# Weight scaling moved from GpSimd to ScalarE, and register loads moved one block ahead, in an attention and expert kernel

**Profile.** How to read it: one execution, slowest core, us unless ns; L and a number is a source line. 1 busy time by engine, 2 the same in 40 slices (tenths; PEclk the granted TensorE clock), 3 DMA queues, 4 the chain that set the end, 5 groups by cost and what they waited for, 6 DMA issues and landing times.

```text
span 554.1 us, 9140 instructions
## 1 busy us (share of the span) xinstructions
PE 381.2 (69%) x3252; PEld 263.4 (48%) x3252; DVE 350.1 (63%) x886; ACT 197.2 (36%) x397; POOL 236.5 (43%) x215
## 2 busy tenths in 40 slices
PE   1465988969997886104999999920066585585687
PEld 1344656756675665102666666620023452453555
DVE  5986678757676653864333333307869779769753
ACT  4013434434455354300333333310026245245252
POOL 4959869497765232254697221037042040010000
PEclk9979899999999898656999999975569789798799
DMA  6686473664633000510343122011001000000000
GB/s 225 208 262 226 140 234 127 212 192 152 211 108 120 2 21 20 171 39 17 97 144 100 56 63 60 31 57 55 21 1 38 0 20 1 1 20 1 1 20 20
DMA packets 39675, 48.40 MB, mean 87 GB/s; under 512 B 3056, under 2 KB 31600, under 8 KB 39632
## 3 DMA queue, kind: packets, MB, share of 16 engines
q1 hardware_dynamic: 37760, 42.70, 24.2%
q0 software_dynamic: 1872, 5.11, 3.5%
HBM read 34.31 MB, written 13.50 MB: 86 GB/s over the span
## 4 chain that ended last, share of the span: by engine, by line
PE 40%; DVE 31%; POOL 11%; DMA 6%; issue 5%; ACT 4%; SPq 1%; DVEq 0%; POOLq 0%
POOL we L549 4%; PE dve_b L1432 3%; DMA stage<-in_weights 3%; DVE we L1352 3%; DVE we L1300 3%; DVE nmx L949 2%; PE act_b L1432 2%; POOL we L546 2%; POOL stage L547 2%; DVE work L931 2%; DMA stack_rows<-misc 2%; PE turn_b L1707 2%; PE act_b L1718 2%; PE act_b L1720 2%; PE act_b L1719 2%
## 5 line engine op out<-in xcount | busy, mean ns | idle before, releaser
L949 DVE TENSOR_REDUCE nmx<-dve_b 128x2 bf16<-128x512 f32 (+1 forms) x96 | 59.9, 679 | 4.8 <-PE dve_b L1462 4.5
L1461 PE MATMUL dve_b<-region 128*128 128x128 f16 (+1 forms) x256 | 41.1, 270 | 25.9 <-DVE nmx L949 14.8
L707 ACT ACTIVATE probs<-act_b 128x512 f32<-128x512 f32 x96 | 50.5, 604 | 22.9 <-PE act_b L1491 22.9
L652 POOL TENSOR_TENSOR krstd<-kvar,const 128x2 f32<-128x2 f32 x8 | 5.6, 705 | 117.9 <-DVE kvar L1313 103.3
L549 POOL TENSOR_TENSOR we<-stage,we 128x1024 f16<-128x1024 f32 x24 | 51.0, 2127 | 2.0
L629 POOL DMA_INDIRECT vcols<-token_rows,index x23 | 23.4, 1017 | 53.7 <-PE turn_b L1684 30.2
L1218 DVE TENSOR_TENSOR probs<-turn_b,probs 128x512 f16<-128x512 f32 x23 | 15.9, 691 | 36.0 <-ACT probs L813 36.0
L1461 PEld LDWEIGHTS dve_b<-region 128*128 128x128 f16 x256 | 21.0, 104 | 36.8 <-DVE nmx L949 20.4
L1487 PE MATMUL act_b<-region 128*128 128x256 f16 (+1 forms) x128 | 37.6, 334 | 0.4 <-ACT probs L707 0.4
L1489 PE MATMUL act_b<-nmR,pick 128*128 128x256 bf16 (+1 forms) x256 | 37.8, 250 | 0.0
L546 POOL TENSOR_SCALAR we<-stage 128x1024 f16<-128x1024 f32 x24 | 26.0, 1081 | 22.6 <-DMA stage<-in_weights 22.6
(11 more groups left out here) (245 smaller groups left out, 1119.3 us busy)
## 6 DMA issues: line engine op xcount, KB each, us to landing
stage<-in_weights SPq DMA_DIRECT2D x24, 512.0 KB, 5.0
stage<-in_weights SPq DMA_DIRECT2D x11, 384.0 KB, 3.6
stack_rows<-misc SPq DMA_DIRECT2D x8, 512.0 KB, 3.2
stack_rows<-misc SPq DMA_DIRECT2D x16, 256.0 KB, 3.7
region<-stack_rows SPq DMA_DIRECT2D x16, 256.0 KB, 2.8
region<-stack_rows SPq DMA_DIRECT2D x32, 128.0 KB, 3.2
expert_rows<-probs SPq DMA_DIRECT2D x23, 128.0 KB, 1.9
xres<-in_x SPq DMA_DIRECT2D x4, 256.0 KB, 7.4
```

Source lines behind the costliest of these rows:

```text
L707: act.activation(probs[:, k % 6, :], act_b(name)[:], ACT.Exp, scale=SCORE_DOWN).then_inc(act_used.sem, 1)
L949: dve.tensor_reduce(nmx[h][:, t, h0:h0 + nh], dve_b(name)[:].rearrange("p (h n) -> p h n", h=nh), X, ALU.max, negate=True).then_inc(dve_us ...
L1461: pe.matmul(bank[:, i, :], qbd_[:, hp, ab, t * P:(t + 1) * P], kst_[:, hp, 0:keys], start=(i == 0), stop=False, skip_group_check=True)
```

**Starting point.**

- median of 3 runs: 556.29 us (555.67 to 556.49)
- the profiled execution: 555.89 us, span 554.1 us, mean granted TensorE clock 0.877
- busy PE / PEld / DVE / ACT / POOL: 381.2 / 263.4 / 350.1 / 197.2 / 236.5 us
- chain that ended last: PE 40%, DVE 31%, POOL 11%, DMA 6%, issue 5%, ACT 4%
- attention part, blocks, tail (from the timeline): to about 239 us, 255 to 366 us, then to the end

**Computes.**

```python
x = x + attention(layernorm(x), ctx, ctx)          # 16 heads of 16, causal
h = layernorm(x)
r = h + attention_qkvo(rmsnorm(h, w_ln1))          # Wq, Wk, Wv, Wo
x = x + r + moe(rmsnorm(r, w_ln2))                 # 8 experts, top 2, inner size 512
x = x + wkv(w, u, layernorm(x), ctx)               # a scan over 256 tokens
x = x + ffn(layernorm(x))                          # 8 experts of 128, top 2, and a shared one
# moe: y[t] = sum over the token's two experts e of
#      cw[t, e] * Wd[e] @ (silu(Wg[e] @ x[t]) * (Wu[e] @ x[t]))
```

**Change tried.** Every unit of the attention and first expert weights (27 of 36) is now scaled by ScalarE in place, in the staging buffer, and ScalarE then copies the scaled unit to the upper half; GpSimd waits for that and subtracts. The nine units of the second experts stay as they were. ScalarE's units stand at fixed places among its other work: behind the first probabilities (and second values), behind the second, between the third and the fourth, and at the end of a slot for the first unit of the next. TensorE loads the register of block 0 ahead of the blocks, and that of block k + 1 behind the up product of block k, where before it loaded all 23 ahead of block 0.

```diff
--- before.py
+++ after.py
@@ -381,6 +381,8 @@
         pick_ready = sem("pick_ready")
         cleared = sem("cleared")
         staged = [sem(f"staged{s}") for s in range(STAGES)]
+        w_high = sem("w_high")
+        w_scaled = sem("w_scaled")
         w_ready = sem("w_ready")
         context_ready = signal("context_ready", batches)
         highs = signal("highs", high_events())
@@ -543,9 +545,12 @@
                 high, low = (w[:, c:c + n] for w in w_at[kind])
                 s = stage[u % STAGES][:, 0:n]
                 pool.wait_ge(staged[u % STAGES], 16 * (u // STAGES + 1))
-                step(pool.tensor_scalar(high, s, W_UP, 0.0, ALU.mult, ALU.add))
-                step(pool.tensor_scalar(s, s, W_UP, 0.0, ALU.mult, ALU.add))
-                wait_step()
+                if u < E_UNITS:
+                    pool.wait_ge(w_high, u + 1)
+                else:
+                    step(pool.tensor_scalar(high, s, W_UP, 0.0, ALU.mult, ALU.add))
+                    step(pool.tensor_scalar(s, s, W_UP, 0.0, ALU.mult, ALU.add))
+                    wait_step()
                 pool.tensor_tensor(low, s, high, ALU.subtract).then_inc(w_ready, 1)
 
             halves = col(COL_HALF, 4).rearrange("p (k t) -> p k t", k=2)
@@ -728,6 +733,20 @@
                 act.wait_ge(act_filled.sem, act_filled.at(name))
                 act.activation(xT_of(w)[:].rearrange("p s c n -> p (s c n)"), act_b(name)[:].bitcast(F16), ACT.Copy).then_inc(act_used.sem, 1)
 
+            unit = 0
+
+            def weight_highs(n=1):
+
+                nonlocal unit
+                for u in range(unit, min(unit + n, E_UNITS)):
+                    kind, c, cols = UNITS[u]
+                    act.wait_ge(staged[u % STAGES], 16 * (u // STAGES + 1))
+                    s = stage[u % STAGES][:, 0:cols]
+                    act.activation(s, s, ACT.Copy, scale=W_UP).then_inc(w_scaled, 1)
+                    act.wait_ge(w_scaled, u + 1)
+                    act.activation(w_at[kind][0][:, c:c + cols], s, ACT.Copy).then_inc(w_high, 1)
+                    unit = u + 1
+
             def gap_exponential(w):
                 act.wait_ge(gap_ready.sem, gap_ready.at(w))
                 act.activation(gap[:], gap[:], ACT.Exp).then_inc(gap_exp.sem, 1)
@@ -758,10 +777,13 @@
                     high(f"x{p}", None, x1T[:, 0], chunks=True)
                 if w is not None:
                     high(f"hT{w}", A_UP, xT_of(w)[:, 0])
+                rest = UNITS_OF[s] - 1 if s >= 0 else UNITS_OF[s]
                 if m is not None:
                     probabilities(m, 0)
                 if p is not None and p >= BATCH:
                     second_values(p)
+                if rest > 0:
+                    weight_highs()
                 if w is not None:
                     square(w)
                 if p is not None and p >= BATCH:
@@ -771,15 +793,22 @@
                 if m is not None:
                     probabilities(m, 1)
                     unnormalised(m, 0)
+                if rest > 1:
+                    weight_highs()
                 if w is not None:
                     upper_rows(w)
                 if m is not None:
                     probabilities(m, 2)
+                if rest > 2:
+                    weight_highs()
+                if m is not None:
                     probabilities(m, 3)
                 if w is not None:
                     turned_rows(w)
                 if m is not None:
                     unnormalised(m, 1)
+                if s < LAST and UNITS_OF[s + 1]:
+                    weight_highs()
                 if w is not None:
                     gap_exponential(w)
             w = LAST - 1
@@ -1722,7 +1751,10 @@
 
             pe.wait_ge(w_ready, E_UNITS)
             pe.wait_ge(blocks_ready, 1)
-            regs = [pe.value_load(offset[0:1, k:k + 1], min_val=0, max_val=(EXPERTS - 1) * 3 * E0) for k in range(BLOCKS)]
+            def weights_of_block(k):
+                return pe.value_load(offset[0:1, k:k + 1], min_val=0, max_val=(EXPERTS - 1) * 3 * E0)
+
+            regs = {0: weights_of_block(0)}
             for k in range(2):
                 turn_block(k)
             for k in range(BLOCKS + 1):
@@ -1731,6 +1763,8 @@
                 if k < BLOCKS:
                     gate_up(act_b, f"G{k}", k, 0, regs[k])
                     gate_up(dve_b, f"U{k}", k, E0, regs[k])
+                    if k + 1 < BLOCKS:
+                        regs[k + 1] = weights_of_block(k + 1)
                 if k + 2 < BLOCKS:
                     turn_block(k + 2)
                 if k:
```

**After the run.** The edit cost 4.0% of the run time.

The kernel after takes 578.39 us (576.68 to 579.28, 4 runs), beside 556.34 us for the kernel before in the same runs: ratio 1.0395, 95% interval 1.0366 to 1.0424. It is 22 us slower. Its profiled execution has a span of 577.4 us.

What follows compares the result with a forecast made beforehand. The prediction named idle TensorE before the expert blocks (register loads) and GpSimd's weight passes in the attention part as what counts: -9.4 + 4 - 5 = -10.4 us from 556.3, about 546 us, range 537 to 556.

Steps and rivals of the forecast that it cites:

- The first two terms: Turn to the expert blocks: 9.4 us saved before the first transpose, 4 us charged for register loads moved into the blocks.
- the second: In the expert blocks: most of the other 22 register loads hidden behind matmuls, 4 us charged for the rest.
- The third: Attention part: GpSimd sheds two passes per expert unit, ScalarE takes them over; 10 us gained, 5 lost, 5 us net gain.
- up to 2.1 us behind each unit: Attention part, ScalarE: exponentials, copies and stack transfers wait this long behind each weight unit; 5 us lost in all.
- The strongest slower case named: No block load hidden (+14.8 against -9.4), a tenth of ScalarE's 55 us on the path, no GpSimd gain: 567 us; slower 0.11.
- the 10 that the prediction counted: Attention part: 10 us gained from VectorE's shorter wait for GpSimd's reciprocal root and faster normalised rows.

**Why the prediction was wrong.**

**The sum.** It read -9.4 us for register loads that no longer stand ahead of the first block, +4 us for those that the blocks do not hide, and -5 us net in the attention part (10 gained, 5 lost), so 546 us in a range of 537 to 556, and faster with a chance of 0.86. The kernel after takes 578.4 us. The first two terms together were about right, the second by luck (below). The third was wrong in sign: with the weight scaling moved alone, and the register loads as before, the kernel took 1.0466 of the kernel before, 26 us more, where -5 was expected.

**The main cause, shown.** The new kernel is slower because ScalarE, which works in order, waits for a weight transfer in the middle of the exponentials. SyncE issues the transfer of a slot's fourth unit only behind that slot's stack transfers; the stack transfers carry an instance's queries and keys to memory and back, and a slot is the stretch in which one instance after another moves on by a step. The unit lands some 5 us after its issue, and ScalarE stands 6.58 us at 108.5 us of the span, 5.71 at 141, and 2.9, 2.1 and 1.1 in three other slots. Behind it stand a group of exponentials, TensorE's value products (8.46 us idle at 109.3 us), VectorE, and so the next stack. With that one transfer issued ahead of the stack transfers, and nothing else changed, the kernel took 0.9926 of the kernel before in place of 1.0395, 26 us less; with the unit moved behind the exponentials instead, 0.9897. In the kernel before, GpSimd stood for such late transfers about as long (waited for: us in total, times, longest):

```profile
POOL we L546 <- DMA stage<-in_weights: 22.6, 6, 7.1
```

TensorE's value products then waited only 0.3 us for exponentials, because no exponential was in GpSimd's order. But the waits were not free there: the units' transfers are 7.3% of the chain between 28 and 235 us (some 15 us), and GpSimd's three passes another 20%, with the roots behind them. The same wait cost more on ScalarE.

**The step that failed.** The prediction said that exponentials, copies and stack transfers would wait "up to 2.1 us behind each unit". That prices a unit by ScalarE's two passes and puts the wait in front of them at nothing, though it measured up to 6.58 us in the middle of the exponentials and cost 26 us in the end. It was to be read before the result: the trace before had the waits of up to 7.1 us of GpSimd for staged weights, and the diff gives ScalarE the same semaphore to wait on (`staged`). The strongest slower case named, 567 us, leaned on the passes and on unhidden loads, and so missed it too.

**The clock gives some of it.** TensorE, starved in those waits, has its granted clock at 0.69 from 112 to 118 us and at 0.84 over 70 to 154 us, where it was at 0.98. It is busy 394.4 us for the same 3252 instructions, beside 381.2; with the transfer early it is 385.2. Some 9 us of busy time thus come and go with the wait. How much of the 26 us that is cannot be told, since part of it falls where TensorE was not last.

**The passes.** The prediction let a tenth of ScalarE's 55 us reach the end. With one of the two passes left out (and done by GpSimd) the kernel took 9 us less as it stands (a ratio of 1.0236 in place of 1.0395) and 11 us less with the transfer early as well (0.9729 in place of 0.9926). One pass is 27.6 us of work, so about a third of it shows in the time, where a tenth was expected. The two differences are uncertain by about 6 and 5 us, but both lie above nothing.

**What GpSimd gave back was smaller than the rows say.** VectorE's normalised rows fell from 1287 ns in the mean to 719, and its wait for the root from 13.0 us to 9.2. These are about 9 us and 4 us, in line with the 10 that the prediction counted. But VectorE's busy time as a whole fell by 3.0 us only (350.1 to 347.1), since other instructions of it took longer, such as the four adds of the attention result to the rows (1216 ns in the mean before, 2146 after).

The group of the normalised rows in the kernel after, and then in the one that differs from it by the early transfer (busy, mean ns | idle before):

```profile
L960 DVE TENSOR_SCALAR work<-xres,mv,rstd 128x256 f32<-128x256 f32 x16 | 10.8, 719 | 9.2 <-POOL rstd L561 9.2
```

```profile
L960 DVE TENSOR_SCALAR work<-xres,mv,rstd 128x256 f32<-128x256 f32 x16 | 12.7, 832 | 6.4 <-POOL rstd L561 6.4
```

The Trainium skill, in GPSIMD Engine Reference, section Specifications, says that GpSimd shares its SBUF interfaces with VectorE, with contention for VectorE's instructions in a two-port mode or with two SBUF inputs. For the normalised rows the trace agrees in direction: with GpSimd at 181.9 us in place of 236.5 they take 44% less; the adds above, which have two SBUF inputs, take longer. That GpSimd's passes beside them set either time was not tested. The end time gained little. With the early transfer the kernel took 0.9926 of the kernel before, and with the register loads moved alone 0.9885: the weight scaling on ScalarE, without its wait, is worth +2 us (-1 to +6) if the two parts add up, and not the -5 of the prediction. In the profiles, with the early transfer and both passes on ScalarE, the attention part ends at 241.5 us, beside 239.4 in the kernel before and 235.9 in a profile of the same attention code: the relief and the two passes about cancel. Only with one pass and the early transfer together does it end clearly earlier, at 227.2 us. How much of that gain the early transfer would give the kernel before by itself was not tried.

**The register loads.** They alone took 0.9885 of the kernel before, -6.4 us, where the prediction had -9.4 + 4 = -5.4. The wait in front of the first transpose fell by 9.7 us, from 15.6 to 5.8. Inside the blocks nothing of a load is seen: in the two kernels the transposes of the hidden rows follow one another in 4.56 us. Before, and then after:

```profile
266.57 0.60 PE L1707 MATMUL turn_b<-const,probs 128*128 128x128 f32 x4
271.13 0.60 PE L1707 MATMUL turn_b<-const,probs 128*128 128x128 f32 x4
```

```profile
290.77 0.60 PE L1736 MATMUL turn_b<-const,probs 128*128 128x128 f32 x4
295.33 0.60 PE L1736 MATMUL turn_b<-const,probs 128*128 128x128 f32 x4
```

The 4 us that the prediction charged for unhidden loads were about what is given back, but for another reason, so that this term came out by luck. From the first transpose of rows to the second of hidden rows the kernel before takes 11.6 us (254.94 to 266.57), the kernel after 15.7 (275.12 to 290.77): most matmuls of the first two blocks come 0.43 us apart, the lower level of the clock, where five did before, and that makes about 2.8 of the 4.1 us; the second transpose waits for its gather (0.84 us idle), about 0.5; and the first hidden rows come about 0.7 later behind the gate and up products, with VectorE's row of small operations in front of them at 6.2 us in place of 4.9. With the register loads moved alone the same stretch is 15.5 us (241.76 to 257.26), so it goes with the loads and not with the weights.

**What to carry to other kernels.**

Before work is moved to another engine, look at what it waits for as well as at how long it takes: ScalarE took its work in order here, and the wait for a transfer, which had let TensorE's value products wait 0.3 us for exponentials while it stood on GpSimd, let them wait 24.4 us once it stood in front of exponentials (6.7 with the transfer issued early). Look up where in the issuing queue that transfer stands, and either issue it earlier or place the work where it has surely landed; here either was worth 26 to 28 us of 578, with the same work on the same engine. A gain in one group of rows is not yet a gain in time: without the wait the moved work was worth nothing that can be told from noise. Register loads ahead of a loop, with nothing to overlap, can be put one iteration ahead into it; here that was worth 6.4 us.

**What the runs showed of the hardware.**

- A register load on TensorE's queue is recorded with 0.30 us, but in a row of 23 the next comes 0.67 us later (239.5 to 254.2 us for 22 steps). In DMA: Bandwidth & Descriptors, section Latency and other measured facts, the Trainium skill gives such a load a floor of about 600 ns, which agrees. One in each block of 4.56 us, behind six matmuls of 0.22 us each, left no gap in TensorE's records.
- A wait of some 8 us of TensorE was followed by slower matmuls: eight value products took 1.10 us at 117.78, with the granted clock at 0.81 from 118 to 126 us, where the same eight took 0.66 us at 100.80 in the kernel before, with the clock at 1.00 from 98 to 112.
